# Swin block: DMA transposes of the MLP issued from ScalarE's queue, and LN2's refinement split between attention's drain and the first MLP units

### Which function is being tuned?

```python
x1 = shortcut + out                      # after attention
h = _ln(x1, norm2_g, norm2_b)            # (x - mean) / sqrt(var + eps) * g + b
h = gelu(h @ fc1_w + fc1_b)              # 48 -> 192, exact gelu
h = h @ fc2_w + fc2_b                    # 192 -> 48
return x1 + h
```

### What does the change do?

- The DMA transposes of the MLP go from SyncE's queue to ScalarE's: ScalarE waits for `s_mlo` of unit t+2 before its third gelu piece, and issues the transpose behind that piece. SyncE only stores, each unit in one DMA instead of two.
- `EARLY` becomes 6. The refinement of the first 6 units (42 columns, tiles `var_e`, `std_e`, `refined_e`) runs inside the drain: variance and `Sqrt` in step 65, the four VectorE instructions in step 66. That of the other 58 units (406 columns) runs on VectorE in MLP step -1, after the low half of unit 1.
- The pads are no longer whole buffers: eight small memsets, issued after that second refinement. TensorE, not ScalarE, waits for `s_pads`, before the first fc2.
- A `Gelu` of one element behind the second `Sqrt` loads ScalarE's gelu table ahead of the first unit.

```diff
-EARLY = 8
+EARLY = 6
...
+        def refine(link, var, std, rstd_, square, refined):
+            link(nc.vector.reciprocal(rstd_, std))
+            link(nc.vector.tensor_tensor(square, rstd_, rstd_, ALU.mult))
+            link(nc.vector.scalar_tensor_tensor(square, square, -0.5, var, ALU.mult, ALU.mult))
+            return nc.vector.scalar_tensor_tensor(refined, square, 1.5, rstd_, ALU.add, ALU.mult)
...
+                if isinstance(t, int) and t == UNITS + 1:
+                    act.wait_ge(s_var2, 1)
+                    nc.scalar.activation(std_e[:, :, :], var_e[:, :, :], ACT.Sqrt).then_inc(s_std2, 1)
...
+                if isinstance(t, int) and t == UNITS + 1:
+                    nc.vector.tensor_scalar(var_e[:, :, :], sqsum2[:, 0:EARLY, :], 1.0 / C, EPS, ALU.mult, ALU.add).then_inc(s_var2, 1)
...
+                if isinstance(t, int) and t == UNITS + 2:
+                    dve.wait_ge(s_std2, 1)
+                    refine(link, var_e[:, :, :], std_e[:, :, :], rstd_e[:, :, :], square_e[:, :, :],
+                           refined_e[:, :, :]).then_inc(s_rstd2, 1)
...
                 if exists(t - 1):
                     sp.wait_ge(s_yo, done(t - 1))
-                    store(0)
-                elif exists(t):
-                    sp.wait_ge(s_h, 3 * done(t))
-                if exists(t + 2):
-                    sp.wait_ge(s_mlo, done(t + 2))
-                if exists(t - 1):
-                    store(1)
-                if exists(t + 2):
-                    sp.dma_start_transpose(hT[par][:, :, :], htok[par][:, :, :].rearrange("p c n -> p (c n)"))\
-                      .then_inc(s_hT[par], 16)
+                    sp.dma_start(out[bass.ds(t - 1, 1), :, :].rearrange("u p n -> p (u n)"),
+                                 ybuf[1 - par][:, :]).then_inc(s_store[1 - par], 16)
...
                 if exists(t):
                     gelu(1)
+                if exists(t + 2):
+                    act.wait_ge(s_mlo, done(t + 2))
                 if exists(t):
                     gelu(2)
-
-            for k, part in enumerate(parts):
-                act.wait_ge(s_var2, k + 1)
-                nc.scalar.activation(std2[:, part, :], var2[:, part, :], ACT.Sqrt).then_inc(s_std2, 1)
+                if exists(t + 2):
+                    act.dma_start_transpose(hT[par][:, :, :], htok[par][:, :, :].rearrange("p c n -> p (c n)"))\
+                      .then_inc(s_hT[par], 16)
+
+            act.wait_ge(s_var2, 2)
+            nc.scalar.activation(std2[:, :, :], var2[:, :, :], ACT.Sqrt).then_inc(s_std2, 1)
+            nc.scalar.activation(ssum[:, 0:1], std_e[:, 0, 0:1], ACT.Gelu)
...
-            for k in (*gel, *gl):
-                i = nc.vector.memset(k[:, :, :], 0.0)
-            i.then_inc(s_pads, 1)
+
+            def clear_pads():
+                for k in (*gel, *gl):
+                    nc.vector.memset(k[:, :, HTOK:GW], 0.0)
+                    i = nc.vector.memset(k[:, 1, 3 * PT:HTOK], 0.0)
+                i.then_inc(s_pads, 1)
...
+                if isinstance(t, int) and t == -1:
+                    dve.wait_ge(s_std2, 2)
+                    refine(link, var2[:, :, :], std2[:, :, :], rstd2[:, :, :], square2[:, :, :],
+                           refined2[:, :, :]).then_inc(s_rstd2, 1)
+                    clear_pads()
```

More of the change, by code:

```diff
@@ L105, in swin_block_kernel @@
         sqsum2 = sb("sqsum2", [PT, UNITS, CH], f32)
+        var_e, std_e, rstd_e, square_e, refined_e = (sb(name, [PT, EARLY, CH], f32) for name in
+                                                     ("var_e", "std_e", "rstd_e", "square_e", "refined_e"))
         xc = [sb(f"xc{i}", [PT, CH, C], f32) for i in range(2)]
@@ L941, in swin_block_kernel, with refined_of @@
         mxn = [sb(f"mxn{i}", [PT, CH, C], f32) for i in range(2)]
[L942 to L947, removed]
+        var2, std2, rstd2, square2, refined2 = (sb(name, [PT, UNITS - EARLY, CH], f32) for name in
+                                                ("var2", "std2", "rstd2", "square2", "refined2"))
+        def refined_of(u):
+            if isinstance(u, int) and u < EARLY:
+                return of_unit(refined_e, u)
+            return of_unit(refined2, u - EARLY)
         def g_high(par):
@@ L974, in step @@
             def step(t, par):
[L975 to L978, removed]
                 if exists(t - 1):
                     sp.wait_ge(s_yo, done(t - 1))
-                    store(0)
-                elif exists(t):
-                    sp.wait_ge(s_h, 3 * done(t))
-                if exists(t + 2):
-                    sp.wait_ge(s_mlo, done(t + 2))
-                if exists(t - 1):
-                    store(1)
-                if exists(t + 2):
-                    sp.dma_start_transpose(hT[par][:, :, :], htok[par][:, :, :].rearrange("p c n -> p (c n)"))\
-                      .then_inc(s_hT[par], 16)
+                    sp.dma_start(out[bass.ds(t - 1, 1), :, :].rearrange("u p n -> p (u n)"),
+                                 ybuf[1 - par][:, :]).then_inc(s_store[1 - par], 16)
             mlp_phase(sp, step)
             for par in range(2):
-                sp.wait_ge(s_store[par], 32 * UNITS // 2)
+                sp.wait_ge(s_store[par], 16 * UNITS // 2)
         @block.gpsimd
@@ L1011, in step @@
                     wait(pool, s_mlo, done(u - 2))
-                    nc.gpsimd.tensor_tensor(mxn[1 - par][:, :, :], xc[1 - par][:, :, :], spread(of_unit(refined2, u)),
+                    nc.gpsimd.tensor_tensor(mxn[1 - par][:, :, :], xc[1 - par][:, :, :], spread(refined_of(u)),
                                             ALU.mult).then_inc(s_mxn, 1)
@@ L1027, in gelu @@
                                          scale=1.0 / (SX * SWT)).then_inc(s_g, 1)
-                if isinstance(t, int) and t == 0:
-                    act.wait_ge(s_pads, 2)
                 if exists(t + 2):
@@ L1067, in step @@
                 if exists(t - 1):
+                    if isinstance(t, int) and t == 1:
+                        pe.wait_ge(s_pads, 2)
                     pe.wait_ge(s_gl, 3 * t)
@@ L1094, in link @@
                 dve.wait_ge(s_newton, chain[0])
[L1096 to L1105, removed]
+            nc.vector.tensor_scalar(var2[:, :, :], sqsum2[:, EARLY:UNITS, :], 1.0 / C, EPS, ALU.mult, ALU.add).then_inc(s_var2, 1)
             nc.vector.memset(htok[1][:, :, 2 * C:HL], SX)
@@ L1135, in step @@
                     dve.wait_ge(s_y, done(t - 1))
-                    wait(dve, s_store[1 - par], 16 * (t - 1 - (1 - par)))
+                    wait(dve, s_store[1 - par], 8 * (t - 1 - (1 - par)))
                     nc.vector.scalar_tensor_tensor(ybuf[1 - par][:, :].rearrange("p (c n) -> p c n", n=C),
```

### Where does the old version spend its time?

The page is one execution under the profiler, slowest core; times in us unless marked ns, Lnnn a source line. Parts: engine busy times, 40 slices in busy tenths (PEclk is TensorE's granted clock), DMA queues, the critical chain, the costliest instruction groups (busy, mean ns, idle before and its releaser), DMA issues. The chain is left out here.

```text
span 1087.3 us, 45664 instructions
## 1 busy us (share of the span) xinstructions
PE 961.3 (88%) x16004; PEld 764.9 (70%) x16004; DVE 874.4 (80%) x2021; ACT 777.5 (72%) x1733; POOL 775.7 (71%) x971
## 2 busy tenths in 40 slices
PE   0489999999999999999999999999827888878877
PEld 0268888888888888888888888888724555445544
DVE  5678999999999999999999999998665666666664
ACT  0368888888888888888888888888634444444443
POOL 6258888888888888888888888888645455454540
PEclk9999999999999999999999999999967899898988
DMA  1022232232322322322223223222103344343343
GB/s 54 22 74 74 72 77 67 76 77 64 79 72 67 79 68 74 79 63 78 73 67 79 69 71 78 68 78 65 47 1 76 78 91 91 79 92 87 84 86 70
DMA packets 147429, 77.32 MB, mean 71 GB/s; under 512 B 106947, under 2 KB 147172, under 8 KB 147382
## 3 DMA queue, kind: packets, MB, share of 16 engines
q1 hardware_dynamic: 147382, 76.69, 28.9%
HBM read 10.48 MB, written 9.63 MB: 19 GB/s over the span
## 5 line engine op out<-in xcount | busy, mean ns | idle before, releaser
L406 POOL TENSOR_TENSOR pl<-p 113x294 f16<-113x294 f32 x512 | 347.7, 691 | 54.7 <-ACT p L477 43.7
L799 DVE TENSOR_REDUCE rowmax<-banks 113x12 f32<-113x588 f32 x256 | 192.5, 752 | 45.5 <-PE banks L622 45.1
L639 PE MATMUL banks<-Qh,KAg 128*128 128x147 f16 x2048 | 218.2, 228 | 0.0
L477 ACT ACTIVATE p<-banks 113x294 f32<-113x294 f32 x512 | 207.3, 418 | 12.0 <-PE banks L639 8.0
L639 PEld LDWEIGHTS banks<-Qh,KAg 128*128 128x128 f16 x2048 | 166.7, 97 | 31.2
L655 PE MATMUL banks<-Vb,p 113*128 113x36 f16 x3072 | 183.7, 180 | 0.9 <-POOL pl L406 0.9
L1121 DVE TENSOR_TENSOR gl<-gel 128x448 f16<-128x448 f32 (+1 forms) x192 | 111.4, 604 | 86.6 <-ACT gel L1026 86.6
L655 PE MATMUL banks<-Vb,pl 113*128 113x36 f16 x1536 | 169.2, 180 | 0.0
L655 PEld LDWEIGHTS banks<-Vb,p 113*128 113x128 bf16 x3072 | 161.9, 97 | 1.1 <-POOL pl L406 1.1
L1012 POOL TENSOR_TENSOR mxn<-xc,refined 112x336 f32<-112x336 f32 x64 | 78.3, 1224 | 118.1 <-DVE htok L1128 60.3
L608 PE MATMUL banks<-bs_h,idt 113*128 113x294 f16 x512 | 146.6, 294 | 10.5 <-DVE rowmax L799 2.4
(11 more groups left out here) (140 smaller groups left out, 2749.4 us busy)
## 6 DMA issues: line engine op xcount, KB each, us to landing
Qh<-QAB SPq DMA_DIRECT2D x192, 98.0 KB, 2.2
Vb<-Vn SPq DMA_DIRECT2D x256, 54.0 KB, 2.1
xres<-in_x SPq DMA_DIRECT2D x64, 147.0 KB, 2.2
KAh<-KA SPq DMA_DIRECT2D x192, 49.0 KB, 1.9
out_y<-ybuf SPq DMA_DIRECT2D x128, 73.5 KB, 1.7
Qh<-mT SPq DMA_DIRECT2D x128, 4.6 KB, 2.2
hT<-xtok SPq DMA_TRANSPOSE x32, 2.8
hT<-htok SPq DMA_TRANSPOSE x32, 2.8
```

The costliest lines, as they stand in the source:

```text
L406: nc.gpsimd.tensor_tensor(pl[p % 4][:, :, :, 0:N].rearrange("p a w n -> p (a w) n"), p32[p % 4][:, :, :, 0:N].rearrange("p a w n -> p (a w ...
L477: nc.scalar.activation(p32[p % 4][:, :, :, 0:N].rearrange("p a w n -> p w a n"), src, ACT.Exp, scale=1.0 / SB).then_inc(s_exp, 1)
L639: i = nc.tensor.matmul(bank[:, w * COLS:(w + 1) * COLS], KAg[upar][:, 2 * p + w, :, :].rearrange("p g n -> p (g n)"), Qh[upar][:, level, : ...
L799: nc.vector.tensor_reduce(rowmax[:, 2 * p:2 * p + 4, :].rearrange("p (k w) a -> p k (w a)", k=2), sc[0:AP_, :, 0:2 * COLS].rearrange("p k ...
```

### What were the times without the change?

| | before |
|---|---|
| median of 3 runs | 1092.91 us (1088.15 to 1093.2) |
| the profiled execution | 1089.08 us |
| its span, first to last instruction | 1087.3 us |
| busy PE / DVE / ACT / POOL | 88% / 80% / 72% / 71% |
| granted TensorE clock, mean | 0.961 |
| attention block | to about 802.4 us |
| MLP block | from 802.4 us to the end, 285 us |

### What was predicted before the run?

The MLP was taken as bound by transposes waiting behind ybuf and stores. Loop 21 us and start 5.6 us less took 1089.08 to 1062.5; 2 us for slower runs gave 1064.5, range 1046 to 1096 (own range 1056 to 1074).

### Faster or slower?

The kernel now needs 3.6% less time.

The changed kernel takes 1053.89 us (median of 4 runs, 1052.08 to 1054.42), the one before 1093.06 us in the same comparison: ratio 0.9639, 95% interval 0.9594 to 0.9683. The forecast was 1064.5 us. The profiled execution took 1052.08 us, with a span of 1050.3 against 1087.3.

What follows compares the result with a forecast made beforehand.

Steps and rivals of the forecast that it cites:

- What bounded the kernel before: MLP: transpose of unit t+2 stood behind ybuf and two stores, its 2.75 us flight in the chain; 4.08 us a unit.
- The ring: MLP step after the change: ScalarE to VectorE and back to ScalarE ends last, 3.70 us a unit.
- The issue: Issuing the transpose on ScalarE's queue: 1.22 us taken in full, without waiting for the third gelu piece's end.
- Rivals 1 and 2: Transpose issue on ScalarE: waits for third piece's end, 1094 us (0.15); or holds ScalarE partly or not, 1028 to 1046 (0.10).
- The flight costs nothing: MLP transposes: flight from issue to landing costs no time as long as it is under about 5 us.
- Rival 4: MLP transposes land late because stores interleave; at 6 us flight, 4.2 us a unit, 1094 us; chance 0.05.
- The spells at half clock: MLP loop: short spells of TensorE at half clock, partly swallowed by slack, cost 5 us in all.
- Rival 3: TensorE's clock in the MLP stays at half, 5.07 us a unit; 1119 us if two thirds are; chance 0.07.
- The last three intervals: End of the MLP loop: units 62 and 63 have no transpose, so three ybuf intervals at 3 us.
- The start: Start of the MLP: first ybuf at about 821.3 against 826.92, 5.6 us earlier, bounded by VectorE's refinement.
- The drain: End of attention: four refinement instructions take about 1.2 us, partly swallowed; 0.5 us later.
- VectorE's 815.6: MLP start: time when VectorE ends refinement and pad memsets, first split against 821.44; said to hide a longer table load.

Runs made afterwards that it cites:

- move_only: The kernel before with only the transposes moved to ScalarE's queue behind the third gelu piece and one store a unit; 1060.76 us, ratio 0.9728.
- extra_on_scalar: The changed kernel with one more 32-byte DMA a unit on ScalarE's queue, behind the transpose; 1095.19 us, ratio 1.0067 to the kernel before.
- unrolled kernel: The changed kernel with the MLP's 69 steps all written out, no hardware loop; 1047.54 us, ratio 0.9629 to the kernel before.
- extra_on_sync: The changed kernel with one more 32-byte DMA a unit on SyncE's queue, ahead of the store; 1053.66 us, ratio 0.9676 to the kernel before.

### Why the prediction held, point by point

*What bounded the kernel before*: right. The move alone shortens the loop by 28.7 us, the whole change by 28.4, and the earlier start alone not at all. Taking `ybuf` and the stores from ahead of the transpose without changing the queue gives more still. The shorter unit at full clock is 11.3 of the 28.4, though; the rest is time that spells of a slow clock had cost while fc1 and fc2 stood in the chain. That they no longer cost it follows from the move (in move_only's hardware loop there is none either). Part of it is that the chain no longer passes through TensorE, as extra_on_scalar shows at a clock of 0.81. Why the clock fell less often as well, 0.98 against 0.91, no run shows.

*The ring*: right in its stations. Forecast 3.70, measured 3.54 and 3.85 in turn, 3.70 on average. That the sum is exact is luck, as single terms were off both ways and cancel. High half to gelu is 0.39 instead of 0.61. In the kernel before, ScalarE waited there for fc1 in one step of two:

```profile
954.80 1.49 ACT L1026 ACTIVATE gel<-banks 128x448 f32<-128x448 f32 x3 [0.20 <-PE banks L1059]
```

The return to the high half is 0.19 and 0.50 instead of 0.10, the second where the loop's branch stands in ScalarE's order. The written-out steps, which have neither register instructions nor branch, take 3.36.

*The issue*, the term that the trace did not show: 1.23 us, against 1.22 on SyncE's queue, all of it in the ring and overlapping the third piece. I had taken this value between bounds of 0 and of 1.22 behind the piece's end. That it is in the ring in full is shown by extra_on_scalar and by the long issues of the unrolled kernel; that it overlaps the piece, by the trace after. Rivals 1 and 2 fall with it.

*The flight costs nothing*: right, 2.8 us as before by the median, at most 4.2, and fc1 waited for it twice in 200 us, 1.1 and 0.6 us. The rule of the Trainium skill, "DMA: Bandwidth & Descriptors", section on issuing engines not being separate DMA queues, that DMAs of several engines interleave on the same 16 and save only issue time, does not contradict this: no bandwidth was gained (DMA share 0.42 against 0.40, with the same transfers in less time), and the gain was one of order. Rival 4 did not happen.

*The spells at half clock*: the term of 5 us was mis-sized. They are all but gone from the loop (clock 0.98 after, 0.91 before), and cost 0.4 us: the first 60 intervals took 222.4 us against 60 x 3.70. Rival 3, a clock that stays at half, did not happen; in extra_on_scalar, with the longer unit, the clock did fall to 0.81, and it cost nothing there. With the shorter unit of 3.36 us it does cost: in the unrolled kernel two intervals at half clock took 4.22 and 4.24 us. The last three intervals took 6.3 instead of 9. These two terms make the 7.3 us by which the loop was overestimated (236 against 228.7).

*The start*: 7.0 instead of 6.1 us inside the block; the eight memsets took 0.5 us together, not 1.5, and the long refinement 4.5, not 5.0, while the low half of unit 1 was done 6.8 us into the block, not 6.2. *The drain*: 0.8 instead of 0.5 later; the four refinement instructions took 1.6 us, not 1.2, as one of them ran 0.70. The table load is 1.28 again, between the `Sqrt` and the one-element gelu, 0.02 behind the one and 0.02 ahead of the other: no drain of the size that the prediction quotes shows. It was not hidden. The prediction said that 1.4 us more on ScalarE there would be covered by VectorE's 815.6; but that 815.6 was itself worked out from the low half of unit 1, which stands behind the table load on ScalarE, and so it does in the trace. The forecast of the start came out near because its own sum had these terms in the path; what it said about hiding them was wrong.

*The total*: 1064.5 against 1053.89. For the profiled execution it was 1062.5 against 1052.08. Of these 10.4 us, 7.3 are the loop, 0.9 the start, -0.3 the drain, 0.2 the end, and 2.2 are attention, which ran that much shorter in this execution without any effect of the change; the rest is rounding. The 2 us laid on for the other runs came out as 1.8.

### What carries over to other kernels?

In a queue that works in order, ask of each transfer what stands ahead of it that it does not need: here taking a store's wait from ahead of the transpose on the same queue was worth more (ratio 0.9416) than changing the engine that issues (0.9639). Issuing a DMA from a compute engine's queue is priced by its issue time, once per use, if that engine is in the ring (0.57 us issued cost 0.68 us a unit), and by nothing on an idle queue (extra_on_sync). When a chain of waits has been cut, draw the ring that remains, sum it from rows, and take the slack of everything else against it. Split a gain into the units at full clock and the slow spells before calling it pace: here the second part was the larger one.

### What did the runs show of the hardware that was not expected?

A DMA transpose is issued in 1.21 to 1.24 us by the median, from SyncE's queue as from ScalarE's, and in the hardware loop none took over 1.5. In kernels with all steps written out, 4 to 12 of the 64 took 1.6 to 2.6 us, on either queue; the cause is open. ScalarE's queue begins the issue at most 0.02 us after the start of the activation ahead of it, so issue and arithmetic overlap in full.
